# Two gated attention and feed-forward layers on one core: expert products in float32r parts, and a new order of the early work

**Profile.** The page is one execution under the profiler, slowest core; times in us unless marked ns, Lnnn a source line. Parts: engine busy times, 40 slices in busy tenths (PEclk is TensorE's granted clock), DMA queues, the critical chain, the costliest instruction groups (busy, mean ns, idle before and its releaser), DMA issues.

```text
span 828.6 us, 9837 instructions
## 1 busy us (share of the span) xinstructions
PE 713.0 (86%) x3424; PEld 299.6 (36%) x3424; DVE 525.3 (63%) x1126; ACT 442.8 (53%) x560; POOL 147.1 (18%) x286
## 2 busy tenths in 40 slices
PE   4487995899899999999899999999889989987745
PEld 1132341344333443334433443334334424433323
DVE  1284454866777567766777667766497769775242
ACT  2135653565334563366333663346886587758735
POOL 5143412201001011012010121010321122021131
PEclk9976897999999999999999999999999999989987
DMA  5893556621211051022311050120622041200000
GB/s 184 209 259 113 188 186 204 184 78 37 43 38 40 27 153 38 3 58 84 77 40 39 28 144 12 39 77 27 191 53 79 14 116 53 53 2 8 20 0 26
DMA packets 39921, 66.72 MB, mean 81 GB/s; under 512 B 6080, under 2 KB 14784, under 8 KB 39616
## 3 DMA queue, kind: packets, MB, share of 16 engines
q1 hardware_dynamic: 39024, 65.57, 28.2%
q10 hardware_dynamic: 848, 0.53, 0.2%
HBM read 38.29 MB, written 27.26 MB: 79 GB/s over the span
## 4 chain that ended last, share of the span: by engine, by line
PE 63%; ACT 11%; DVE 11%; issue 7%; POOL 6%; DMA 1%; SPq 0%; POOLq 0%; DVEq 0%; ACTq 0%
PE psX L789 14%; PE psO L731 13%; PE psX L668 8%; PE psS L703 8%; PE psT L717 6%; DVE mx L1092 4%; ACT pt L923 4%; PE psX L768 3%; PE psX L680 3%; PE psX L689 2%; DVE xs L1223 2%; ACT xn L895 2%; ACT hh L972 1%; ACT parts L886 1%; POOL lnw L568 1%
## 5 line engine op out<-in xcount | busy, mean ns | idle before, releaser
L1092 DVE TENSOR_REDUCE mx<-psS 128x1 f32<-128x512 f32 x512 | 325.3, 680 | 145.5 <-PE psS L703 145.4
L923 ACT ACTIVATE pt<-psT 128x1024 f32<-128x1024 f32 x256 | 261.9, 1023 | 244.1 <-PE psT L717 242.0
L703 PE MATMUL psS<-ks,qs 48*128 48x512 f32 x512 | 148.0, 507 | 27.0 <-DVE mx L1092 15.6
L731 PE MATMUL psO<-pt,vg 128*32 128x512 f32 x1024 | 145.3, 641 | 0.1
L717 PE MATMUL psT<-qs,ks 50*128 50x512 f32 x512 | 116.5, 435 | 22.8 <-ACT pt L923 19.1
L789 PE MATMUL psX<-moe,xnt 128*128 128x512 f32 x256 | 127.0, 618 | 4.1 <-DVE xs L1223 4.1
L703 PEld LDWEIGHTS psS<-ks,qs 48*128 48x128 f32 x512 | 56.8, 188 | 163.4 <-DVE mx L1092 82.2
L1223 DVE SCALAR_TENSOR_TENSOR xs<-psX,coef,xs 128x256 f32<-128x256 f32 x128 | 61.8, 483 | 50.0 <-PE psX L789 47.1
L551 POOL TENSOR_TENSOR parts<-qf,parts 128x512 fp32r<-128x512 f32 x32 | 41.0, 1282 | 201.1 <-ACT parts L886 194.0
L789 PEld LDWEIGHTS psX<-moe,xnt 128*128 128x128 f32 x256 | 43.3, 189 | 70.2 <-issue 44.0
L717 PEld LDWEIGHTS psT<-qs,ks 50*128 50x128 f32 x512 | 51.0, 190 | 42.5 <-ACT pt L923 37.0
(11 more groups left out here) (117 smaller groups left out, 619.4 us busy)
## 6 DMA issues: line engine op xcount, KB each, us to landing
ks<-kd SPq DMA_DIRECT2D x64, 192.0 KB, 3.7
qs<-qd SPq DMA_DIRECT2D x64, 192.0 KB, 4.6
kd<-parts SPq DMA_DIRECT2D x16, 512.0 KB, 2.8
qd<-parts SPq DMA_DIRECT2D x16, 512.0 KB, 2.7
kd<-parts SPq DMA_DIRECT2D x16, 256.0 KB, 3.4
qd<-parts SPq DMA_DIRECT2D x16, 256.0 KB, 3.4
ctxb<-in_ctxT SPq DMA_DIRECT2D x7, 512.0 KB, 3.6
xs<-in_x SPq DMA_DIRECT2D x4, 512.0 KB, 7.7
```

What stands on the lines that cost most here:

```text
L703: mm(psS[:, i % 3, :], qs[at:at + KR, 2 * g + a, k * P:(k + 1) * P], ks[at:at + KR, 2 * g + a, :], start=True, stop=True).then_inc(pe_s, 1)
L731: i = mm(psO[32 * j:32 * j + 32, :], vg[:, p % 2, k, g * GH + j, :], pt[:, s % RING, j, :], start=k == 0, stop=k == NT - 1, tile_position= ...
L923: a(pt[:, G % RING, 2 * half:2 * half + 2, :], psT[:], ACT.Exp, scale=SCALE).then_inc(a_exp, 1)
L1092: v.tensor_reduce(mx[:, w // GH % 2, r, col:col + 1], psS[:, i % 3, :], AX.X, ALU.max).then_inc(v_max, 1)
```

**Timings so far.**

| | before |
|---|---|
| time, median of 3 runs | 828.56 us |
| the profiled execution: its own time, its span | 830.41 us, 828.6 us |
| TensorE busy | 713.0 us (86%) |
| VectorE busy | 525.3 us (63%) |
| ScalarE busy | 442.8 us (53%) |
| GpSimd busy | 147.1 us (18%) |
| chain that ended last, by engine | TensorE 63%, ScalarE 11%, VectorE 11%, issue 7%, GpSimd 6% |
| mean granted clock of TensorE | 0.948 |

**Computes.**

```python
x = x + tanh(g_xattn[0]) * L0_xattn(layernorm(x), ctx, ctx, ...)   # softmax(q @ k.T / 4) @ v, then @ Wo.T + bo
x = x + tanh(g_ffn[0])   * L0_ffn(layernorm(x), router_w, router_b, expert_weights)
x = x + tanh(g_xattn[1]) * L1_xattn(layernorm(x), ctx, ctx, ...)
x = x + tanh(g_ffn[1])   * L1_ffn(layernorm(x), w1, w2)

# L0_ffn: probs = softmax(tokens @ router_w.T + router_b); top 2, renormalised to w
y_all = einsum('nh,ehd->ned', x, expert_weights)      # all 8 experts for all tokens
out   = einsum('nk,nkh->nh', w, take(y_all, top_i))
# L1_ffn: bitlinear(x, w) = quant_act(x) @ quant_weight(w).T
s  = clip(mean(|w|), 1e-5); wq = clip(round(w / s), -1, 1) * s
h  = gelu(bitlinear(x, w1)); out = bitlinear(h, w2)
```

**Modification.**

- **Expert products.** Tokens and expert weights are each split into a high part, rounded to float32r, and a low part, the float32r difference. A product becomes three: high by high, high by low, low by high, all added up in one bank. ScalarE makes the high parts and GpSimd the low ones: the tokens in slot 13 of stages 1 to 4, the weights once, in eight parts in slots 1 to 8 of stage 1.
- **Weight sums.** The sum over partitions that GpSimd's `partition_all_reduce` took is a product with a matrix of ones on TensorE.
- **Early work.** The second half of K and Q of sequence 0, its values, and the normalisation, the transposes and half of Q of sequence 1 come before the first S. Sequence 0 is normalised on VectorE. The keys of sequences 2 and 3 move from stage 0 to stage 1. Weight quantisation is cut into eight parts in place of four.
- **Half normalisations.** A normalisation of four tiles is two of two tiles, in neighbouring slots.
- **Gelu burst.** The four first products of the second feed-forward part use `psT`, `psX`, `psT`, `psX` in place of the reverse, and the two value projections of the next sequence are put between them.

```diff
-XKINDS = ("SPLIT", "VV", ...)
+MOE_PARTS = 8
+XKINDS = ("WS", "SPLIT", "VV", ...)
...
-    put(lead, 20, ("SPLIT", ("K", 0, 1)))
-    put(lead, 21, ("SPLIT", ("Q", 0, 1)), ("LD", ("w1",)))
-    pair(lead, 22, "VV", 0)
...
-    put(lead, 26, ("RELOAD", (0, 3)), ("LNN", (1, 0, NT)))
-    pair(lead, 27, "XT")
-    pair(lead, 29, "SPLIT", "Q", 1)
+    put(lead, 29, ("SPLIT", ("Q", 1, 1)))
...
-    pair(0, 21, "SPLIT", "K", 2, step=2)
-    pair(0, 25, "SPLIT", "K", 3, step=2)
-    put(0, 14, ("ABSALL", ()))
+    put(0, 10, ("WS", ()))
+    for q, s in enumerate((11, 13, 15, 19, 21, 23, 25, 27)):
+        put(0, s, ("QUANT", (q // 4, q % 4)))
+    pair(1, 1, "SPLIT", "K", 2, step=3)
+    pair(1, 6, "SPLIT", "K", 3, step=10)
+    for i in range(MOE_PARTS):
+        put(1, 1 + i, ("MH", (i // 4, i % 4)))
...
-            put(p, 3, ("LNN", (p - 2, 0, NT)))
+            put(p, 3, ("LNN", (p - 2, 0, 2)))
+            put(p, 4, ("LNN", (p - 2, 2, 4)))
...
             pair(p, 12, "XT")
+            pair(p, 13, "XH")
...
-            put(p, 16, *[("F1", (t,)) for t in range(NT)])
+            for t in range(NT):
+                if p < NP - 1 and t < 2:
+                    put(p, 16, ("VV", (p + 1, t)))
+                put(p, 16, ("F1", (t,)))
...
+    out += [("SPLIT", ("K", 0, 1))] + [("XT", (c,)) for c in range(NC)]
+    out += [("ST", (1, t)) for t in range(NT)] + [("LNC", (1, 0, NT)), ("SPLIT", ("Q", 0, 1))]
+    out += [("VV", (0, 0)), ("VV", (0, 1)), ("LNN", (1, 0, NT))] + [("XT", (c,)) for c in range(NC)]
+    out += [("SPLIT", ("Q", 1, 0))]
...
+            def tokens_low(c):            # GpSimd
+                g.tensor_tensor(xl[:, c, :], xnt[:, c, :], xh[:, c, :].bitcast(F32), ALU.subtract).then_inc(p_xl, 1)
+            def experts_low(c, i):
+                g.tensor_tensor(moel[:, c, at], moe[:, c, at], moeh[:, c, at].bitcast(F32), ALU.subtract
...
-                g.partition_all_reduce(wtot[:], wsum[:], P, RADD).then_inc(p_sum, 1)
+                mm(o[:, 0:2], ones[:], wsum[:], start=True, stop=True).then_inc(pe_ws, 1)
...
-                if due(a_f1, n("F1")):
-                    pe.wait_ge(a_f1, n("F1"))
+                if due(a_f1, n("F1") - 1):
+                    pe.wait_ge(a_f1, n("F1") - 1)
...
                 for k in range(NC):
-                    i = mm(o, xnt[:, k, t * P:(t + 1) * P], moe[:, k, e2 * S:(e2 + 1) * S],
-                           start=k == 0, stop=k == NC - 1)
+                    mm(o, xh[:, k, tok], moeh[:, k, at], start=k == 0, stop=False)
+                    mm(o, xh[:, k, tok], moel[:, k, at], start=False, stop=False)
+                    i = mm(o, xl[:, k, tok], moeh[:, k, at], start=False, stop=k == NC - 1)
...
-                if t % 2 == 0:
+                if t % 2:
                     ...                   # F1 takes psX, else psT
...
+            def tokens_high(c):           # ScalarE
+                a(xh[:, c, :], xnt[:, c, :], ACT.Copy).then_inc(a_xh, 1)
+            def experts_high(c, i):
+                a(moeh[:, c, at], moe[:, c, at], ACT.Copy).then_inc(a_mh, 1)
...
+            def normalise():              # VectorE, sequence 0
+                for t in range(NT):
+                    v.tensor_scalar(xn[:, t, :], xs[:, 0, t, :], lnw[:, 0, 3, t:t + 1], lnw[:, 0, 4, t:t + 1],
+                                    ALU.mult, ALU.add).then_inc(v_xn, 1)
```

More of the change, by code:

```diff
@@ L26 @@
 AX = mybir.AxisListType
-RADD = bass.bass_isa.ReduceOp.add
 P = 128
@@ L50 @@
 SCALE = DH ** -0.5
-XKINDS = ("SPLIT", "VV", "XT", "OT", "OP", "RT", "ME", "XB", "HT", "F2", "MT", "NT")
+MOE_PARTS = 8
+XKINDS = ("WS", "SPLIT", "VV", "XT", "OT", "OP", "RT", "ME", "XB", "HT", "F2", "MT", "NT")
 class Count:
@@ L96, in work_table @@
     lead = -1
-    put(lead, 20, ("SPLIT", ("K", 0, 1)))
-    put(lead, 21, ("SPLIT", ("Q", 0, 1)), ("LD", ("w1",)))
-    pair(lead, 22, "VV", 0)
-    for t in range(NT):
[L101 to L106, removed]
-    put(lead, 26, ("RELOAD", (0, 3)), ("LNN", (1, 0, NT)))
-    pair(lead, 27, "XT")
-    put(lead, 28, ("BIAS", (1, 0)))
@@ L110, in work_table @@
-    pair(lead, 29, "SPLIT", "Q", 1)
-    put(lead, 30, ("LNC", (2, 0, NT)))
-    put(0, 0, ("LNN", (2, 0, NT)), ("LD", ("o",)), ("BIAS", (2, 0)))
-    pair(0, 1, "XT")
+    put(lead, 21, ("RELOAD", (0, 2)))
+    put(lead, 22, ("RELOAD", (0, 3)))
+    put(lead, 23, ("BOB", ()))
+    put(lead, 25, ("BIAS", (0, 0)))
+    put(lead, 26, ("LD", ("w1",)))
+    put(lead, 28, ("LD", ("w2",)))
+    put(lead, 29, ("SPLIT", ("Q", 1, 1)))
+    for t in range(NT):
+        st(0, t, 2, t)
+        st(0, 9 + t, 3, t)
@@ L114, in work_table @@
+    put(0, 0, ("LD", ("o",)), ("BIAS", (1, 0)))
     put(0, 1, ("LD", ("rt",)))
[L115 to L118, removed]
+    put(0, 3, ("LNC", (2, 0, NT)), ("SPLIT", ("K", 1, 0)), ("ABS", (0,)))
+    put(0, 4, ("LD", ("moe0",)))
+    put(0, 5, ("LNN", (2, 0, 2)), ("SPLIT", ("K", 1, 1)), ("ABS", (1,)))
+    put(0, 6, ("LNN", (2, 2, 4)))
     pair(0, 7, "XT")
-    pair(0, 9, "SPLIT", "Q", 3)
@@ L121, in work_table @@
[L121 to L127, removed]
-    pair(0, 21, "SPLIT", "K", 2, step=2)
-    pair(0, 25, "SPLIT", "K", 3, step=2)
-    put(0, 22, ("LD", ("v1",)))
-    put(0, 26, ("LD", ("q1",)))
-    put(0, 8, ("ABS", (0,)))
-    put(0, 12, ("ABS", (1,)))
-    put(0, 14, ("ABSALL", ()))
-    put(0, 18, ("SCALES", ()))
@@ L136, in work_table @@
-    for k in range(2):
-        for i in range(2):
-            put(0, 20 + 4 * k + 2 * i, ("QUANT", (k, i)))
+    put(0, 8, ("BIAS", (2, 0)))
+    put(0, 9, ("SPLIT", ("Q", 2, 0)), ("LD", ("moe1",)))
+    put(0, 10, ("WS", ()))
+    put(0, 11, ("SPLIT", ("Q", 2, 1)))
+    put(0, 13, ("VV", (1, 0)), ("LNC", (3, 0, NT)))
+    put(0, 15, ("VV", (1, 1)), ("LNN", (3, 0, 2)))
+    put(0, 16, ("LNN", (3, 2, 4)))
+    pair(0, 17, "XT")
+    put(0, 18, ("BIAS", (3, 0)))
+    pair(0, 19, "SPLIT", "Q", 3, step=2)
@@ L140, in work_table @@
+    pair(0, 23, "SPLIT", "K", 4, step=2)
+    put(0, 22, ("LD", ("v1",)))
+    put(0, 26, ("LD", ("q1",)), ("CTX", (2,)))
+    pair(0, 27, "SPLIT", "K", 5, step=2)
+    put(0, 30, ("CTX", (3,)))
+    for q, s in enumerate((11, 13, 15, 19, 21, 23, 25, 27)):
[4 more added lines that the diff above has]
+        put(1, 1 + i, ("MH", (i // 4, i % 4)))
     for p in range(1, NP):
@@ L142, in work_table @@
         if p < NP - 1:
-            put(p, 11, ("VV", (p + 1, 0)))
-            put(p, 15 if l == 0 else 2, ("VV", (p + 1, 1)))
+            if l == 0:
+                put(p, 11, ("VV", (p + 1, 0)))
+                put(p, 15, ("VV", (p + 1, 1)))
             if p + 1 >= B + 2:
@@ L187, in work_table @@
     pair(NP, 3, "OT")
-    put(NP, 4, ("OP", (1, b, 0)), ("ST", (b, 0)), ("ST", (b, 1)), ("LNC", (b, 0, 2)))
-    put(NP, 4, ("OP", (1, b, 1)), ("ST", (b, 2)), ("ST", (b, 3)), ("LNC", (b, 2, 4)), ("LNN", (b, 0, 2)))
+    put(NP, 4, ("OP", (1, b, 0)), ("ST", (b, 0)), ("ST", (b, 1)), ("LNC", (b, 0, 2)), ("LNN", (b, 0, 2)))
+    put(NP, 4, ("OP", (1, b, 1)), ("ST", (b, 2)), ("ST", (b, 3)), ("LNC", (b, 2, 4)))
     put(NP, 5, ("XQ", (0, 2)), ("LNN", (b, 2, 4)), ("XI", (0, 2)), ("XB", (0, 2)), ("XQ", (2, 4)), ("F1", (0,)))
@@ L198, in table @@
 def table():
-    out = [("ST", (0, t)) for t in range(NT)] + [("LNC", (0, 0, NT)), ("LNN", (0, 0, NT)), ("SPLIT", ("K", 0, 0))]
-    out += [("XT", (c,)) for c in range(NC)]
+    out = [("ST", (0, t)) for t in range(NT)] + [("LNC", (0, 0, NT)), ("SPLIT", ("K", 0, 0)), ("LNV", ())]
+    out += [("SPLIT", ("K", 0, 1))] + [("XT", (c,)) for c in range(NC)]
     out += [("SPLIT", ("Q", 0, 0)), ("RELOAD", (0, 0)), ("RELOAD", (0, 1))]
+    out += [("ST", (1, t)) for t in range(NT)] + [("LNC", (1, 0, NT)), ("SPLIT", ("Q", 0, 1))]
     out += [("LD", (one,)) for one in ("bo", "x2", "k1", "x3")]
+    out += [("VV", (0, 0)), ("VV", (0, 1)), ("LNN", (1, 0, NT))] + [("XT", (c,)) for c in range(NC)]
+    out += [("SPLIT", ("Q", 1, 0))]
     work = work_table()
@@ L263, in build @@
         rbb = sb("rbb", [P, NE])
+        at = (nc.sbuf_base + 31) // 32 * 32
         moe = sb("moe", [P, NC, NE * D])
+        moel = nc.alloc_sbuf_tensor_at("moel", [P, NC, NE * D], F32R, offset=at)
         w1q = sb("w1q", [P, NC, HID], BF16)
@@ L269, in build @@
         wsum = sb("wsum", [P, 2])
-        wtot = sb("wtot", [P, 2])
+        ones = sb("ones", [P, P])
         wmean = sb("wmean", [P, 2])
@@ L308, in build @@
         junk = sb("junk", [P, 1])
+        at = (nc.sbuf_base + 31) // 32 * 32
         hh = sb("hh", [P, NT, HID])
+        moeh = nc.alloc_sbuf_tensor_at("moeh", [P, NC, NE * D], F32R, offset=at)
+        at = (nc.sbuf_base + 31) // 32 * 32
         hq = sb("hq", [P, 2, HID], BF16)
         hqt = sb("hqt", [P, 2, HID // P, P], BF16)
+        xh = nc.alloc_sbuf_tensor_at("xh", [P, NC, S], F32R, offset=at)
+        xl = nc.alloc_sbuf_tensor_at("xl", [P, NC, S], F32R, offset=at + NC * S * 4)
         xi = sb("xi", [P, NT, D], BF16)
@@ L346, in build @@
         pe_nt = sem("pe_nt")
+        pe_ws = sem("pe_ws")
```

(120 more changed lines are left out.)

**After the run.** Faster: a run takes 3.3% less time than it did.

The kernel after takes 808.25 us (median of 10 runs, 795.78 to 814.33), against 828.19 us before (median of 10, 825.15 to 832.57). The ratio is 0.967, with a 95% interval of 0.9626 to 0.9714: 3.3% or 27 us faster.

A forecast was written before the change was run, and what follows sets the result against it. The prediction took TensorE to set the pace in the second halves of stages 1 to 4, before and after. Its terms, 26 + 7 + 6 + 5 - 3 = 41 us less, gave 787 us, range 771 to 804 us.

The forecast's parts named there:

- the gelu part: New order of the second feed-forward part's first products, counted together with the half normalisations as a gain of 5 us.
- The experts: Second halves of stages 1 to 4: six float32r products save 0.46 us in each of 64 pieces; 26 us counted.
- the splits: Splitting the expert weights on ScalarE and GpSimd in stage 1, counted as a cost of 3 us.
- The fear that a float32r product over 128 partitions runs at half the rate of a bfloat16 one: Expert pieces each grow by 1.0 us, kernel about 878 us; this and the like given 5%.
- The all-reduce: On GpSimd, with TensorE idle 8.44 us behind it; replacing it by a product with ones gives about 7 us.
- The early work: In the lead, work pulled forward fills TensorE's 11.04 us wait for the reload of queries; 6 us gained.
- the moved keys: Keys of sequences 2 and 3, moved from stage 0 to stage 1, were taken as neutral.

**Why the forecast had the direction right and the size too large.**

The forecast was 787 us, 41 us less than before, with a range of 771 to 804 us. The ratio says 27 us less, about 801 us, inside the range and near its end; the median of all runs, 808.25 us, lies above it. The main cause of the distance is the gelu part: forecast as a gain, it costs 19 us. Without it the kernel is 46 us faster than before, more than the 41 us forecast for the whole. So the errors of the parts had opposite signs, and that their sum still fell inside the range is partly luck.

- **The gelu part is the step that failed.** The forecast gave the new gelu order and the half normalisations together a gain of 5 us. With the gelu part undone the kernel takes 785.0 us (ratio to before 0.9443 in place of 0.967), so it costs 19 us. Putting back only the value projections, from between the four products to slots 2 and 11, gave 14 us (ratio 0.9502); putting back only the order of banks gave nothing (0.9703). The diff shows the two things that should have been asked: what the projections filled where they had been, and what waits behind them where they go. They had filled TensorE's wait for GpSimd (1.26 us now), and they went ahead of the gelus: ScalarE now waits 2.41 and 2.51 us for the first two products, of which at full clock 0.22 and 2.51 us are left. How the 14 to 19 us divide between these waits and the lower clock, and over the stages, is not shown: at full clock the second half of stage 5 is 2.8 us longer with the projections ahead of the gelus (40.9 against 38.1 us).
- **The clock was left out of the sum.** No term of the forecast held it, and no single price for it fits all kernels here. In the kernel after, an execution of 802.6 us has 117 us of half clock (mean clock 0.927) and one of 794.0 us 97 us (0.939): 8.6 us for 20 us of half clock, 0.43 us for each. The Trainium skill ("TensorE: Matmul & The Clock Gate", section Terms) prices time at a reduced clock at itself times the share of the clock that is missing, 0.5 us for each at half clock; these runs come near it with 0.43. Other kernels do not: with the gelu part undone, executions of 784.9 and 780.1 us have 83 and 58 us of half clock (0.19 for each), and with the experts changed alone two of 810.1 and 809.3 us have 113 and 92 us (0.04 for each). In the runs behind the ratios the kernel after has 107 us of half clock on average and spans 799.2 us, the one with the gelu part undone 70 us and 782.2 us. The 37 us between them are worth 7 us at 0.19 and 16 us at 0.43, out of 17 us. This is an estimate from how runs go together, and not a run with the clock held fixed.
- **What the clock follows was shown in part.** With the gaps in the first halves of stages 5 and 6 filled by work that nothing reads, those halves took 84.5 us and had no half clock, in place of 90.9 us in an execution of 813.0 us of the kernel after. But the kernel as a whole kept its time (ratio 0.9696); in its profile stage 7 and the tail ran at a clock of 0.80. So filling the gaps went with a full clock there, but it is not shown that it saves time in all.
- **The experts: right mechanism, size too large by half.** The forecast took 0.46 us off each of 64 pieces and counted 26 us, less 3 us for the splits. A piece lost 0.33 us (1.91 to 1.59 us), as float32r products step at 0.23 to 0.33 us where 0.24 us had been taken for all. That is 5.2 us less work for TensorE in each half with experts; the halves lost 4.2 us each, 17 us. With the experts changed alone the kernel was 16 us faster (ratio 0.9803), and no cost of the splits showed. The fear that a float32r product over 128 partitions runs at half the rate of a bfloat16 one did not come true: it steps at 0.23 us.
- **The all-reduce: undersized.** 7 us were forecast from its stall of 8.44 us. Taking it out gave 13 us on top of the experts (0.9803 to 0.9647). The stall was followed by products at half clock, and the half of stage 0 that holds it went from 51.0 to 40.3 us, its clock from 0.90 to 1.00.
- **The early work: its gain in the lead did not last.** 6 us were forecast, with the moved keys neutral. By difference of two kernels (experts and weight sums, 0.9647; all but the gelu part, 0.9443) early work, half normalisations and the weight quantisation in eight parts together gave 17 us; no run parts them. In the profiles of the two, of 798.2 and 784.9 us, the first exponential comes at 61.4 and 53.2 us. Stage 0 takes 93.0 and 91.3 us, though the keys of two sequences have left it, and the first half of stage 1, where they now stand, 37.7 and 46.4 us: up to there 1.2 us are left. Up to there the one has 20 us of half clock and the other 48 us, so whether the keys or the clock took back what the lead gave is not shown. The first halves of stages 2 to 5, where a normalisation is halved, take 6.4 us less in all (41.3 us each in stages 2 to 4, in place of 42.1 to 43.6 us); that fits the halved normalisations, but was not tested alone. Another 5.2 us lie in the second half of stage 7 with the tail, which had 38 us of half clock and now has 19 us.

**What to carry to other kernels.**

Before a piece of work is moved in a table that engines walk in order, read what it fills where it stands and who waits behind the place it goes to: 7.7 us of TensorE work moved out of gaps to the front of the gelus cost 14 us. Where TensorE is the busiest engine, price a stall as its length plus the half clock behind it; taking out the all-reduce with its stall of 8.4 us gave 13 us, 10.7 us of them in the half stage that held it. Count products split into float32r parts by the piece, here 1.59 us for six 128x512 products in float32r against 1.91 us for two in float32, and not by the rate of one product in the middle of a run.

**What the runs showed of the hardware that was not expected.**

- A wait of 1.26 us of TensorE, with 5.26 us of 6.80 us busy around it, was followed by 6.8 us at half clock (0.50). In the kernel before a stretch with 0.01 us busy in 8.4 us, its own clock already at 0.74, was followed by 6.0 us at 0.51.
- The same kernel spans 794.0 us at a mean clock of 0.939 in one execution and 802.6 us at 0.927 in another. Five profiles of kernels whose tables agree up to the middle of stage 0 have 98.5, 99.2, 99.7, 104.3 and 106.6 us there. A change of 1% in such a kernel can't be read from one profile.
- What a microsecond at half clock goes with differs by kernel: 0.43 us of span in the kernel after, 0.19 us with the gelu part undone and 0.04 us with the experts changed alone.
